# Summing the remaining fields' table rows by adding gathers instead of on VectorE, in a logic-tower kernel

## The chip, the cores and the metric

The kernel runs on one core of one Trainium2 chip. The metric is the device time of one execution in microseconds (us). Three executions of the kernel before took 537.47, 537.64 and 538.33 us, so the median is 537.64.

## The reference

A batch of 512 samples looks up eight rows of 1024 floats, one in each of eight tables (`e[:, f] = tbl_f[ids[:, f]]`). Two of the fields (`not_idx` = 2, 3) go through a two-layer "NOT" network that ends in tanh, two pairs of fields (`and_pairs` = (0,1), (2,3)) through an "AND" network and one pair (`or_pairs` = (4,5)) through an "OR" network:

```python
iv = field_vectors.at[:, not_idx, :].set(tanh(relu(x_not @ Wn1 + bn1) @ Wn2 + bn2))
and_out = relu(concat(iv[:, a], iv[:, b]) @ Wa1 + ba1) @ Wa2 + ba2      # or_out likewise
remaining = 1.0 - processed            # 1 for fields in no pair: here fields 6 and 7
z = (and_out.sum(1) + or_out.sum(1) + einsum('bfh,f->bh', iv, remaining)) / count
h = relu(concat(z, dense_ctx) @ W_top1 + b_top1); h = relu(h @ W_top2 + b_top2); y = h @ W_top3
```

Which fields are in pairs is data: the kernel works it out from the index arrays. The change is about the term with `remaining`.

## The kernel before

All products are carried in split float32: a weight or data tile is split into a rounded part (`*_hi`, a copy on ScalarE, L726 for weights) and what is left (`*_lo`, a subtraction on VectorE, L896 for weights, L909 and L1122 for data), and TensorE does three matmuls for each, with hi and lo parts (L541 to L543).

The weights come in blocks of 128 x 1024 floats (512 KB), numbered by t. Blocks 0 to 13 are the first NOT layer, 14 to 27 the second, 28 to 55 the first AND layer; these three are done by a scheme of seven products in place of eight, which needs sums of weight blocks. Blocks 56 to 71 are the OR layer (`W_OR` = 56), 72 to 87 the mixing layer of Wa2 and Wo2 (`W_MIX` = 72), and 88 on the top of the network. A block is 24 matmuls. TensorE, ScalarE and VectorE all go through the blocks in this order; a ring of three slots (`RING`) holds the split weights and data, so ScalarE may split block t when TensorE has finished t-3 (`used`), VectorE follows ScalarE (`w_hi_ready`), and TensorE waits for VectorE (`w_ready`, `x_ready`).

SyncE loads the plain weight blocks into `w_ring` (L404), also three slots, and waits for `w_ready` of the block that used the slot before. The weight sums of the seven products are made by DMAs that add to what lies in SBUF (`accum_op`): GpSimd issues them into `w_sum`, four blocks (L476), and for the fifth product (i = 4) into `w_ring` (L483). The last reader of `w_sum` is the AND layer's fourth product (i = 3), blocks 40 to 43.

GpSimd also issues all indirect DMAs (`gather`, L457). Each field slot's rows are fetched as four quarter gathers of 128 KB into one of two `nat` buffers and turned by VectorE (L970) into feature-major regions of `fld`, 24 units u at the blocks of `turn_at`; GpSimd's program order puts the quarters of the unit due at t+2 at its own step t, behind a wait for the turn of unit u-2.

The remaining fields: field rows of all eight fields are gathered again, 32 gathers of 128 rows x 4 KB (r = 0 to 31, field `r // 4`, batch tile `r % 4`), after the AND layer (L515 to L518). Each lands in one of four places in `rem_rows` (`fld[:, 2]`); from block 60 on VectorE multiplies it by the field's weight `rem_e` (0 or 1) and adds it to `rem_sum` (`fld[:, 4]`; L1094, L1098), two per block, and only then may GpSimd gather the next field into the place. The sums are then stored to DRAM and read back in another order (L528, L531; `rem_stored`, `rem_back`), turned by VectorE (`turn_rem`, L1111) at blocks 82 to 85 and added to `z_base` (`add_rem`, L1118) at 83 to 86. The NOT fields' share is weighted and added by VectorE in `weight_nots` (L1103, L1105). `make_z` (L1169) adds it all to the mixing layer's result, and waits for `rem_mixed`.

Of the kernel before, what the change touches and what calls it, by code (L numbers as in the profile page):

```python
# [17 lines left out]
Q = 4  # L18
# [30 lines left out]
def logic_tower(nc, dense, setup_ints, quarter_ids, table, Wn1, Wn2, Wa1, Wa2, Wo1, Wo2, Wt1, Wt2, bias_cols, out):  # L49
# [114 lines left out]

    REM_FIRST = 60
    N_REM = NF * BT

    with ExitStack() as ctx:
# [28 lines left out]
        def flat(v):  # L197
            return v.rearrange("p k b -> p (k b)")
# [6 lines left out]
        rows_01 = flat(fld[:, 4, 0:KH, :]).rearrange("p (t h) -> p t h", t=BT)  # L205
        rem_rows = flat(fld[:, 2, :, :]).rearrange("p (t h) -> p t h", t=BT)
        rem_sum = flat(fld[:, 4, :, :]).rearrange("p (t h) -> p t h", t=BT)
        z_base = fld[:, 0, :, :]
        top_out = fld[:, 3, 0:M2, :]
# [23 lines left out]
        rows_f = scratch(BT * 2).rearrange("p (t s) -> p t s", t=BT)  # L233
        quadrant = scratch(1)
        q_ids_i = scratch(BT * Q * NF, I32).rearrange("p (t f) -> p t f", f=NF)
        q_ids_f = scratch(BT * Q * NF).rearrange("p (t f) -> p t f", f=NF)
# [58 lines left out]
        z_ready = sem("z_ready")  # L295
        rem_used = sem("rem_used")
        rem_stored = sem("rem_stored")
        rem_back = sem("rem_back")
        rem_turned = sem("rem_turned")
        rem_mixed = sem("rem_mixed")  # L300
        mix_step = sem("mix_step")
        not_mixed = sem("not_mixed")
        tail_filled = sem("tail_filled")
# [145 lines left out]
        def _(pool):  # L449
# [35 lines left out]

            def rem_gather(f, bt):
                if f:
                    pool.wait_ge(rem_used, (f - 1) * BT + bt + 1)
                gather(rem_rows[:, bt, :], table, field_rows_i[:, bt, f:f + 1], rem_in[bt])

# [8 lines left out]
            for p in range(KP[NOT1]):  # L499
                add_to_chain(NOT1, 1, p)  # L500
            pool.wait_ge(rows_ready, 4)
            for t in range(W_OR):
# [7 lines left out]
                if t + 2 in turn_at:  # L510
                    gather_quarters(turn_at[t + 2])
            for t in range(W_OR, W_OR + KT):
                if t + 2 in turn_at:
                    gather_quarters(turn_at[t + 2])
            pool.wait_ge(used, pair(AND, 6, 3) + 1)  # L515
            for f in range(NF):
                for bt in range(BT):
                    rem_gather(f, bt)  # L518
            pool.wait_ge(turned, len(UNITS))
# [3 lines left out]
            for at in range(0, 3 * R, R):  # L523
                pool.dma_start(dense_raw[at:at + ND, :], dense).then_inc(dense_in, 16)
                pool.dma_start(dense_w_raw[at:at + ND + 1, :], Wt1[H:H + ND + 1, :]).then_inc(dense_in, 16)
            for bt in range(BT):
                pool.wait_ge(rem_used, (NF - 1) * BT + bt + 1)
                pool.dma_start(rem_dram[:, bt, :], rem_sum[:, bt, :]).then_inc(rem_stored, 16)  # L528
            pool.wait_ge(rem_stored, 16 * BT)
            for i in range(Q):  # L530
                pool.dma_start(  # L531
                    rem_rows[i * R:(i + 1) * R, :, :].rearrange("r t (g c) -> r t g c", g=Q),
                    rem_dram[:, :, i * (H // Q):(i + 1) * (H // Q)].rearrange("(g r) t c -> r t g c", g=Q),
                ).then_inc(rem_back, 16)

# [175 lines left out]
        def _(act):  # L711
# [100 lines left out]
            def split_or_x(x):  # L812
# [3 lines left out]
                act.activation(flat(x_hi[:, x % RING, :, :]), field_b(reg, slot, p), ACT.Copy).then_inc(x_hi_ready, 1)  # L816

            for k in range(2 * KT):
                t = W_OR + k
                if t == W_OR + 2:  # L820
                    finish(AND, 6)
                split_w(t)
                if k % 2 == 0:
                    split_or_x(X_OR + k // 2)

            for j, m in enumerate(ORDER):
# [55 lines left out]
        def _(dve):  # L882
# [114 lines left out]
            for bt in range(BT):  # L997
                first_lo(bt)
            dve.tensor_copy(field_rows_i[:, :, :], ids_f).then_inc(rows_ready, 1)

# [18 lines left out]
            link(dve.tensor_tensor(no_not, is_field[:, 0, :], is_field[:, 1, :], ALU.max))  # L1019
            link(dve.tensor_scalar(no_not, no_not, -1.0, 1.0, ALU.mult, ALU.add))  # L1020
            link(dve.tensor_tensor(rem_e[:, :], remains, no_not, ALU.mult))

            for a in range(2):
# [65 lines left out]

            def rem_add(r):  # L1090
                f, bt = divmod(r, BT)
                dve.wait_ge(rem_in[bt], 16 * (f + 1))
                if f == 0:
                    dve.tensor_scalar(rem_sum[:, bt, :], rem_rows[:, bt, :], rem_e[:, 0:1], None,  # L1094
                                      ALU.mult).then_inc(rem_used, 1)
                    return
                dve.wait_ge(rem_used, r - BT + 1)
                dve.scalar_tensor_tensor(rem_sum[:, bt, :], rem_rows[:, bt, :], rem_e[:, f:f + 1],  # L1098
                                         rem_sum[:, bt, :], ALU.mult, ALU.add).then_inc(rem_used, 1)

            def weight_nots(m):
                t0, t1 = flat(fld[:, 0, 2 * m:2 * m + 2, :]), flat(fld[:, 1, 2 * m:2 * m + 2, :])
                dve.tensor_scalar(t0, t0, rem_t[:, 0:1], None, ALU.mult).then_inc(mix_step, 1)  # L1103
                dve.wait_ge(mix_step, m + 1)
                dve.scalar_tensor_tensor(t0, t1, rem_t[:, 1:2], t0, ALU.mult, ALU.add).then_inc(not_mixed, 1)  # L1105

            rem_turn = flat(fld[:, 5, :, :]).rearrange("p (t k b) -> p t k b", t=BT, k=KT)

            def turn_rem(bt):
                dve.wait_ge(rem_back, 16 * Q)  # L1110
                dve.transpose(rem_turn[:, bt, :, :].rearrange("p k (g r) -> p g k r", g=Q),  # L1111
                              rem_rows[:, bt, :].rearrange("p (g c k) -> p g k c", g=Q, k=KT)).then_inc(rem_turned, 1)

            def add_rem(bt):
                dve.wait_ge(not_mixed, KT // 2)
                dve.wait_ge(rem_turned, bt + 1)
                to = z_base[:, :, bt * P:(bt + 1) * P]
                dve.tensor_tensor(to, to, rem_turn[:, bt, :, :], ALU.add).then_inc(rem_mixed, 1)  # L1118

            def split_x_plain(x, src):  # L1120
# [4 lines left out]
            for k in range(2 * KT):  # L1125
                t = W_OR + k
                split_w(t)
                if k % 2 == 0:
                    x = X_OR + k // 2
                    split_x_plain(x, field_b(reg, 6 + k // KT, k % KT // 2))  # L1130
                if t in turn_at:
                    turn(turn_at[t])
                if k == 0:
                    and_sum(0)
                if k == 3:
                    and_sum(1)
                if t >= REM_FIRST:
                    rem_add(2 * (t - REM_FIRST))
                    rem_add(2 * (t - REM_FIRST) + 1)

            for k in range(2 * KT):
                t = W_MIX + k
                split_w(t)
                if k % 2 == 0:
                    split_x_plain(X_MIX + k // 2, flat(acc[:, k // KT, k % KT:k % KT + 2, :]))
                r = 2 * (t - REM_FIRST)
                if r < N_REM:
                    rem_add(r)
                    rem_add(r + 1)
                if k in (2, 3, 4, 5):  # L1150
                    weight_nots(k - 2)
                if k in (10, 11, 12, 13):
                    turn_rem(k - 10)
                if k in (11, 12, 13, 14):
                    add_rem(k - 11)
                if k == 10:
                    dve.wait_ge(tail_hi, 2)
                    dve.tensor_tensor(tail_x[LO_X, :], dense_raw[LO_X, :], tail_x[LO_X, :].bitcast(F32),
                                      ALU.subtract).then_inc(tail_ready, 1)
                    dve.tensor_tensor(tail_w[LO_W, :], dense_w_raw[LO_W, :], tail_w[LO_W, :].bitcast(F32),  # L1160
                                      ALU.subtract).then_inc(tail_ready, 1)

            def make_z(j):
                m = ORDER[j]
                if j == 0:
                    dve.wait_ge(bias_ready, 1)
                    dve.wait_ge(rem_mixed, BT)
                dve.wait_ge(mix_done, j + 1)
                dve.scalar_tensor_tensor(z_base[:, m, :], mm[:, set_of(m), m % KH, :], mix_bias[:, m:m + 1],  # L1169
                                         z_base[:, m, :], ALU.add, ALU.add).then_inc(z_made, 1)  # L1170

# [72 lines left out]
```

## Time and profile before

| | |
|---|---|
| median of three runs | 537.64 us |
| the profiled execution's own time | 537.35 us |
| its span, first to last instruction | 535.5 us |
| TensorE matmuls busy | 528.9 us (99%), 2381 |
| VectorE busy | 396.4 us (74%) |
| ScalarE busy | 229.5 us (43%) |
| GpSimd busy | 241.2 us (45%) |
| granted TensorE clock | 1.00 throughout |
| moved by DMA | 95.64 MB, 179 GB/s on average |

The profile is one execution. Busy time is time with an instruction in the engine; matmuls are pipelined, and a row shows 390 ns for each though one starts every 227 ns. PE is TensorE, PEld its weight loads, DVE VectorE, ACT ScalarE, POOL GpSimd, SP SyncE. L1098 is line 1098 of the kernel. "<-" behind a bracketed number says what ended the engine's idle time ahead of the row. The DMA share is that of the core's 16 DMA engines; the software queue q0 holds what GpSimd issues, the hardware queue q1 what SyncE issues.

### The profile page before, as it was taken

The page shows a single profiled execution, that of the slowest core. Times are in us where ns is not written, and L with a number is a line of the kernel's source. Part 1 is how long each engine was busy: PE and PEld are TensorE (multiplying, and loading weights), DVE is VectorE, ACT ScalarE, POOL GpSimd, SP SyncE. Part 2 cuts the span into 40 slices and gives each one's busy share as a digit, 9 for nine tenths or more (in the row PEclk, how much of TensorE's full clock was granted, in tenths as well). Part 3 has the DMA queues.
Part 4 walks back from the last instruction along what each step waited for, and adds up shares of the span by engine and source line. Part 5 has one row for each costly group of instructions (what it writes and reads, how often), then busy time and mean ns, then how long its engine had stood idle before and what let it go on. Part 6 is the DMA issues. An engine that isn't in the chain of part 4 may idle for free.

```text
span 535.5 us, 6124 instructions
## 1 busy us (share of the span) xinstructions
PE 528.9 (99%) x2381; PEld 437.7 (82%) x2381; DVE 396.4 (74%) x376; ACT 229.5 (43%) x253; POOL 241.2 (45%) x195
## 2 busy tenths in 40 slices
PE   8999999899999999999999999999999999999998
PEld 8888888788888888888888888888888888888885
DVE  4869799985878798755968887867873994694742
ACT  3536345564558443535354454223232623222422
POOL 5363818048425885572543857455452640000000
DMA  6996879378495887775553545879875789432200
GB/s 181 339 275 101 157 221 220 96 129 186 122 293 170 192 177 143 149 137 106 156 159 120 178 138 159 312 255 302 304 279 195 241 293 248 137 118 80 80 0 1
DMA packets 38048, 95.64 MB, mean 179 GB/s; under 512 B 4534, under 2 KB 5174, under 8 KB 38018
## 3 DMA queue, kind: packets, MB, share of 16 engines
q0 software_dynamic: 20480, 54.74, 40.7%
q1 hardware_dynamic: 17250, 40.40, 23.1%
q8 instruction: 19, 0.31, 0.2%
q10 hardware_dynamic: 288, 0.09, 0.1%
q14 instruction: 11, 0.09, 0.1%
HBM read 93.12 MB, written 2.10 MB: 178 GB/s over the span
## 4 chain that ended last, share of the span: by engine, by line
PE 93%; DVE 4%; DMA 1%; POOL 1%; ACT 1%; issue 0%; DVEq 0%; ACTq 0%
PE mm L541 31%; PE mm L542 30%; PE mm L543 30%; PE mm L552 1%; DVE acc L958 1%; POOL fld L457 1%; DMA fld<-table,rows_i 1%; DVE w_lo L896 1%; DVE x_lo L907 0%; DVE x_lo L909 0%; DMA fld<-setup_ints 0%; DVE fld L970 0%; PE mm L706 0%; DVE fld L995 0%; DVE acc L925 0%
## 5 line engine op out<-in xcount | busy, mean ns | idle before, releaser
L541 PE MATMUL mm<-x_hi,w_hi 128*128 128x512 f32 x744 | 290.2, 390 | 2.2 <-DVE acc L958 1.6
L543 PE MATMUL mm<-x_hi,w_lo 128*128 128x512 f32 x744 | 289.5, 389 | 0.0
L542 PE MATMUL mm<-x_lo,w_hi 128*128 128x512 f32 x744 | 289.5, 389 | 0.0
L541 PEld LDWEIGHTS mm<-x_hi,w_hi 128*128 128x128 f32 x744 | 139.7, 188 | 32.6 <-DVE acc L958 2.0
L543 PEld LDWEIGHTS mm<-x_hi,w_lo 128*128 128x128 f32 x744 | 139.7, 188 | 28.9
L542 PEld LDWEIGHTS mm<-x_lo,w_hi 128*128 128x128 f32 x744 | 139.7, 188 | 28.7
L457 POOL DMA_INDIRECT nat<-table,quarter_rows x96 | 130.9, 1363 | 62.0 <-DVE fld L970 34.6
L726 ACT ACTIVATE w_hi<-w_ring 128x1024 fp32r<-128x1024 f32 x69 | 73.1, 1062 | 181.1 <-PE mm L543 174.7
L896 DVE TENSOR_TENSOR w_lo<-w_ring,w_hi 128x1024 fp32r<-128x1024 f32 x69 | 84.1, 1218 | 71.8 <-ACT w_hi L726 71.8
L457 POOL DMA_INDIRECT fld<-table,field_rows_i x32 | 45.8, 1432 | 47.6 <-DVE fld L1098 34.8
L726 ACT ACTIVATE w_hi<-w_sum 128x1024 fp32r<-128x1024 f32 x24 | 25.5, 1062 | 64.0 <-PE mm L543 48.2
L970 DVE STREAM_TRANSPOSE fld<-nat 128x1024 f32<-128x1024 f32 x24 | 51.6, 2149 | 0.0
L896 DVE TENSOR_TENSOR w_lo<-w_sum,w_hi 128x1024 fp32r<-128x1024 f32 x24 | 29.2, 1215 | 27.3 <-ACT w_hi L726 27.3
L750 ACT ACTIVATE x_hi<-fld 128x1024 fp32r<-128x1024 f32 (+1 forms) x40 | 41.9, 1049 | 7.2 <-DVE fld L934 3.2
L909 DVE TENSOR_TENSOR x_lo<-fld,x_hi 128x1024 fp32r<-128x1024 f32 x30 | 36.6, 1221 | 1.6 <-ACT x_hi L750 1.4
L476 POOL DMA_DIRECT2D w_sum<-Wn x12 | 15.6, 1296 | 47.5 <-DVE w_lo L896 28.0
L1098 DVE SCALAR_TENSOR_TENSOR fld<-fld,rem_e 128x1024 f32<-128x1024 f32 x28 | 34.7, 1279 | 0.5 <-DMA fld<-table,field_rows_i 0.5
L476 POOL DMA_DIRECT2D w_sum<-Wa x12 | 15.5, 1351 | 15.5 <-DVE w_lo L896 11.2
L770 ACT ACTIVATE acc<-acc,bias 128x512 f32<-128x512 f32 x24 | 15.3, 709 | 1.4 <-DVE acc L944 1.4
L907 DVE SCALAR_TENSOR_TENSOR x_lo<-fld,x_hi 128x1024 fp32r<-128x1024 f32 x10 | 12.2, 1222 | 4.3 <-ACT x_hi L750 4.3
L457 POOL DMA_INDIRECT fld<-table,rows_i x12 | 12.5, 1038 | 6.2 <-issue 3.3
L958 DVE TENSOR_TENSOR acc<-mm,acc 128x1024 f32<-128x1024 f32 x12 | 14.1, 1222 | 1.5 <-PE mm L543 1.4
(111 smaller groups left out, 300.6 us busy)
## 6 DMA issues: line engine op xcount, KB each, us to landing
w_ring<-Wa SPq DMA_DIRECT2D x24, 512.0 KB, 4.2
w_ring<-Wo SPq DMA_DIRECT2D x24, 512.0 KB, 4.6
w_ring<-Wn SPq DMA_DIRECT2D x16, 512.0 KB, 4.7
w_sum<-Wn POOLq DMA_DIRECT2D x12, 512.0 KB, 5.8
w_sum<-Wa POOLq DMA_DIRECT2D x12, 512.0 KB, 6.1
w_ring<-Wt SPq DMA_DIRECT2D x5, 512.0 KB, 3.4
w_sum<-Wn SPq DMA_DIRECT2D x4, 512.0 KB, 6.1
w_ring<-Wn POOLq DMA_DIRECT2D x4, 512.0 KB, 10.0
```

The source lines that it names most:

```text
L457: pool.indirect_dma_start(rows, None, tab, bass.IndirectOffsetOnAxis(ap=index, axis=0)).then_inc(signal, 16)
L476: pool.dma_start(as_pair(w_sum[:, c, :]), weight_block(n, mh, kh, p), accum_op=ALU.add).then_inc(chain_added[c], 16)
L541: pe.matmul(bank, wh, xh, start=first, stop=False, skip_group_check=True)
L542: pe.matmul(bank, wh, xl, start=False, stop=False, skip_group_check=True)
L543: return pe.matmul(bank, wl, xh, start=False, stop=last, skip_group_check=True)
L726: act.activation(w_hi[:, t % RING, :], w_source(t), ACT.Copy).then_inc(w_hi_ready, 1)
L750: act.activation(flat(x_hi[:, t % RING, :, :]), src, ACT.Copy, scale=sign).then_inc(x_hi_ready, 1)
L896: dve.tensor_tensor(w_lo[:, t % RING, :], w_source(t), w_hi[:, t % RING, :].bitcast(F32), ALU.subtract).then_inc(w_ready, 1)
L909: dve.tensor_tensor(lo, src, hi, ALU.subtract).then_inc(x_ready, 1)
L958: dve.tensor_tensor(to, banks(even(NOT1) if i == REST else bank_set(NOT1, i), 2 * h, 2), to if i in (3, 4, 6) else s, ALU.add if i in (3, ...
L970: dve.transpose(to.rearrange("p k (g r) -> p g k r", g=Q), nat[:, u % 2, :].rearrange("p (g c k) -> p g k c", g=Q, k=KT)).then_inc(turned, 1)
L1098: dve.scalar_tensor_tensor(rem_sum[:, bt, :], rem_rows[:, bt, :], rem_e[:, f:f + 1], rem_sum[:, bt, :], ALU.mult, ALU.add).then_inc(rem_us ...
```

## The change

The row indices of the remaining sum are built so that a field with `rem_e` = 0 points to an added row of zeros at the table's end (`ZERO_ROW`), and a remaining field to its own row. So the sum needs no weights: the gathers of field 0 write to `rem_sum`, now `w_sum`, and those of fields 1 to 7 add to it in the DMA (`compute_op=ALU.add`), each behind a wait for the gather of the field before in the same place (`rem_in[bt]`). The 32 gathers begin at block 44 (`REM_FIRST` = the first block of the AND layer's fifth product), one at each block of GpSimd's program until block 57, and the other 18 follow at once. The store and the reload come directly behind them, ahead of the dense loads. VectorE no longer multiplies or adds rows. `turn_rem` moves to blocks 68 to 71 and `add_rem` to 69 to 72. The weighting of the first NOT field moves to ScalarE (`make_base`, blocks 59 to 66, with the mixing bias in it), that of the second stays on VectorE (`add_not`, blocks 61, 63, 65, 67).

```diff
-    REM_FIRST = 60
+    ZERO_ROW = table.shape[0] - 1
     N_REM = NF * BT
+    REM_FIRST = pair(AND, 4, 0)
+    REM_TURN = (W_OR + 12, W_OR + 13, W_OR + 14, W_OR + 15)
+    REM_ADD = (W_OR + 13, W_OR + 14, W_OR + 15, W_MIX)
...
-        rem_rows = flat(fld[:, 2, :, :]).rearrange("p (t h) -> p t h", t=BT)
-        rem_sum = flat(fld[:, 4, :, :]).rearrange("p (t h) -> p t h", t=BT)
-        z_base = fld[:, 0, :, :]
+        rem_sum = w_sum
+        rem_nat = flat(fld[:, 4, :, :]).rearrange("p (t h) -> p t h", t=BT)
+        rem_turn = flat(fld[:, 3, :, :]).rearrange("p (t k b) -> p t k b", t=BT, k=KT)
+        z_base = fld[:, 2, :, :]
...
-            def rem_gather(f, bt):
-                if f:
-                    pool.wait_ge(rem_used, (f - 1) * BT + bt + 1)
-                gather(rem_rows[:, bt, :], table, field_rows_i[:, bt, f:f + 1], rem_in[bt])
+            def rem_gather(r):
+                f, bt = divmod(r, BT)
+                index = bass.IndirectOffsetOnAxis(ap=field_rows_i[:, bt, f:f + 1], axis=0)
+                if f == 0:
+                    pool.wait_ge(rows_ready, 4)
+                    pool.wait_ge(w_ready, pair(AND, 3, bt) + 1)
+                    pool.indirect_dma_start(rem_sum[:, bt, :], None, table, index).then_inc(rem_in[bt], 16)
+                else:
+                    pool.wait_ge(rem_in[bt], 16 * f)
+                    pool.indirect_dma_start(rem_sum[:, bt, :], None, table, index,
+                                            compute_op=ALU.add).then_inc(rem_in[bt], 16)
...
                 if t + 2 in turn_at:
                     gather_quarters(turn_at[t + 2])
-            for t in range(W_OR, W_OR + KT):
+                if t >= REM_FIRST:
+                    rem_gather(t - REM_FIRST)
+            for t in range(W_OR, W_OR + 2):
                 if t + 2 in turn_at:
                     gather_quarters(turn_at[t + 2])
-            pool.wait_ge(used, pair(AND, 6, 3) + 1)
-            for f in range(NF):
-                for bt in range(BT):
-                    rem_gather(f, bt)
+                rem_gather(t - REM_FIRST)
+            for r in range(W_OR + 2 - REM_FIRST, N_REM):
+                rem_gather(r)
+            for bt in range(BT):
+                pool.wait_ge(rem_in[bt], 16 * NF)
+                pool.dma_start(rem_dram[:, bt, :], rem_sum[:, bt, :]).then_inc(rem_stored, 16)
+            pool.wait_ge(rem_stored, 16 * BT)
+            pool.wait_ge(t_made, made[pair(AND, 6, KP[AND] - 1)])
+            pool.wait_ge(x_ready, x_count(pair(AND, 5, KP[AND] - 1)))
+            for i in range(Q):
+                pool.dma_start(
+                    rem_nat[i * R:(i + 1) * R, :, :].rearrange("r t (g c) -> r t g c", g=Q),
+                    rem_dram[:, :, i * (H // Q):(i + 1) * (H // Q)].rearrange("(g r) t c -> r t g c", g=Q),
+                ).then_inc(rem_back, 16)
...
+            def make_base(m):
+                if m == 0:
+                    act.wait_ge(bias_ready, 1)
+                    act.wait_ge(finished, 32)
+                    act.wait_ge(x_ready, x_count(pair(AND, 6, KP[AND] - 1)))
+                act.activation(z_base[:, m, :], fld[:, 0, m, :], ACT.Identity, bias=mix_bias[:, m:m + 1],
+                               scale=rem_t[:, 0:1]).then_inc(base_made, 1)
...
-            dve.tensor_copy(field_rows_i[:, :, :], ids_f).then_inc(rows_ready, 1)
...
+            step(dve.tensor_scalar(rem_rows_f, ids_f, float(-ZERO_ROW), None, ALU.add))
             link(dve.tensor_tensor(rem_e[:, :], remains, no_not, ALU.mult))
+            link(dve.tensor_tensor(rem_rows_f, rem_rows_f, rem_e[:, :].unsqueeze(1).to_broadcast([P, BT, NF]), ALU.mult))
+            dve.tensor_scalar(field_rows_i[:, :, :], rem_rows_f, float(ZERO_ROW), None, ALU.add).then_inc(rows_ready, 1)
...
+            def add_not(m):
+                dve.wait_ge(base_made, 2 * m + 2)
+                to = flat(z_base[:, 2 * m:2 * m + 2, :])
+                dve.scalar_tensor_tensor(to, flat(fld[:, 1, 2 * m:2 * m + 2, :]), rem_t[:, 1:2], to, ALU.mult,
+                                         ALU.add).then_inc(base_added, 1)
...
+            def remaining(t):
+                if t in REM_TURN:
+                    turn_rem(REM_TURN.index(t))
+                if t in REM_ADD:
+                    add_rem(REM_ADD.index(t))
...
-                dve.scalar_tensor_tensor(z_base[:, m, :], mm[:, set_of(m), m % KH, :], mix_bias[:, m:m + 1],
-                                         z_base[:, m, :], ALU.add, ALU.add).then_inc(z_made, 1)
+                dve.tensor_tensor(z_base[:, m, :], mm[:, set_of(m), m % KH, :], z_base[:, m, :],
+                                  ALU.add).then_inc(z_made, 1)
```

In VectorE's loops `rem_add` and `weight_nots` are taken out; `remaining(t)` is called at the end of each OR block and in each mixing block, `add_not` at OR blocks k = 5, 7, 9, 11.

## Rows read from the trace of the kernel before

**Rows 1.** The page: TensorE's share of the span, and the chain by engine.
```profile
PE 528.9 (99%) x2381; PEld 437.7 (82%) x2381; DVE 396.4 (74%) x376; ACT 229.5 (43%) x253; POOL 241.2 (45%) x195
...
PE 93%; DVE 4%; DMA 1%; POOL 1%; ACT 1%; issue 0%; DVEq 0%; ACTq 0%
```
**Rows 2.** TensorE's waits: us in total, times, longest.
```profile
PE mm L557 <- POOL ident L453: 1.6, 1, 1.6
PE mm L541 <- DVE acc L958: 1.6, 1, 1.6
```
**Rows 3.** Stretches of 50 us: busy us (instructions) of PE, PEld, DVE, ACT, POOL; clock; DMA share; GB/s.
```profile
150.00:200.00 50.00, 50.00 (x223) 41.40 (x222) 42.00 (x33) 29.26 (x36) 31.78 (x20) 1.00 0.80 211
...
450.00:500.00 50.00, 50.00 (x222) 41.42 (x221) 30.52 (x24) 14.28 (x15) 0.00 (x0) 1.00 0.41 128
```
**Rows 4.** The timeline, ScalarE's weight copies of blocks 68 and 71: start, duration.
```profile
383.31 1.06 ACT L726 ACTIVATE w_hi<-w_ring 128x1024 fp32r<-128x1024 f32 x1 [4.38 <-PE mm L543]
...
399.63 1.06 ACT L726 ACTIVATE w_hi<-w_ring 128x1024 fp32r<-128x1024 f32 x1 [3.43 <-PE mm L543]
```
**Rows 5.** The page's costliest groups: busy us, mean ns, idle before.
```profile
L457 POOL DMA_INDIRECT fld<-table,field_rows_i x32 | 45.8, 1432 | 47.6 <-DVE fld L1098 34.8
...
L1098 DVE SCALAR_TENSOR_TENSOR fld<-fld,rem_e 128x1024 f32<-128x1024 f32 x28 | 34.7, 1279 | 0.5 <-DMA fld<-table,field_rows_i 0.5
```
**Rows 6.** The timeline, VectorE around blocks 59, 60, 68 and 69.
```profile
336.59 2.12 DVE L970 STREAM_TRANSPOSE fld<-nat 128x1024 f32<-128x1024 f32 x1
...
340.89 1.23 DVE L896 TENSOR_TENSOR w_lo<-w_ring,w_hi 128x1024 fp32r<-128x1024 f32 x1
...
384.41 1.23 DVE L896 TENSOR_TENSOR w_lo<-w_ring,w_hi 128x1024 fp32r<-128x1024 f32 x1 [1.82 <-ACT w_hi L726]
385.55 1.22 DVE L1122 TENSOR_TENSOR x_lo<-fld,x_hi 128x1024 fp32r<-128x1024 f32 x1
...
389.85 1.23 DVE L896 TENSOR_TENSOR w_lo<-w_ring,w_hi 128x1024 fp32r<-128x1024 f32 x1 [0.69 <-ACT w_hi L726]
```
**Rows 7.** The timeline, VectorE: the last step of its setup chain, the first copy after.
```profile
22.62 0.17 DVE L1044 SCALAR_TENSOR_TENSOR mix_bias<-bias 128x8 f32<-128x8 f32 x1 [0.15 <-DVE rem_t L1041]
23.11 1.22 DVE L995 COPY fld<-mm 128x1024 f32<-128x1024 f32 x1 [0.32 <-PE mm L552]
```
**Rows 8.** The timeline, GpSimd: the last quarter gather of the last unit.
```profile
331.14 0.95 POOL L457 DMA_INDIRECT nat<-table,quarter_rows  x1 [0.30 <-issue]
```
**Rows 9.** DMA queues, 206 to 212 us (adding weight loads): packets, MB, share of 16 engines.
```profile
q0 software_dynamic: 524, 1.01, 99.2%
```
**Rows 10.** DMA queues, 40 to 46 us (one adding weight load).
```profile
q0 software_dynamic: 276, 0.53, 57.8%
```
**Rows 11.** DMA queues, 355 to 378 us (row gathers, weight loads).
```profile
q0 software_dynamic: 1153, 4.21, 56.4%
q1 hardware_dynamic: 601, 2.20, 27.1%
```
**Rows 12.** The timeline, GpSimd: the last store and the reload of the sums.
```profile
433.55 0.53 POOL L528 DMA_DIRECT2D rem_dram<-fld x1 [0.67 <-DVE fld L1098]
439.90 3.11 POOL L531 DMA_DIRECT2D fld<-rem_dram x4 [5.82 <-DMA rem_dram<-fld]
```
**Rows 13.** DMA queues, 439 to 456 us (the reload, weight loads beside it).
```profile
q0 software_dynamic: 572, 2.10, 53.7%
```
**Rows 14.** Lines L1111 and L1118: ns min/median/max, first and last start.
```profile
L1111 DVE STREAM_TRANSPOSE fld<-fld x4: 2118/2120/2124, 463.1 to 478.3; 128x1024 f32<-128x1024 f32 x4
...
L1118 DVE TENSOR_TENSOR fld<-fld x4: 1180/1181/1219, 469.8 to 484.8; 128x1024 f32<-128x1024 f32 x4
```
**Rows 15.** The timeline, TensorE's first 50 transposes.
```profile
1.62 7.40 PE L557 MATMUL mm<-ident 128*128 128x128 f32 x50 [1.62 <-POOL ident L453]
```
**Rows 16.** The stretch 6 to 8 us, columns as in rows 3.
```profile
6.00:8.00 2.00, 2.00 (x21) 2.00 (x20) 1.12 (x1) 1.79 (x2) 1.69 (x2) 1.00 0.76 196
```
**Rows 17.** The stretch 300 to 316 us, columns as in rows 3.
```profile
300.00:316.00 16.00, 16.00 (x72) 13.26 (x71) 12.73 (x11) 7.97 (x10) 11.38 (x9) 1.00 0.53 171
```

More of the change, by code:

```diff
@@ L234, in logic_tower @@
         quadrant = scratch(1)
+        rem_rows_f = scratch(BT * NF).rearrange("p (t f) -> p t f", f=NF)
         q_ids_i = scratch(BT * Q * NF, I32).rearrange("p (t f) -> p t f", f=NF)
@@ L295, in logic_tower @@
         z_ready = sem("z_ready")
-        rem_used = sem("rem_used")
         rem_stored = sem("rem_stored")
@@ L300, in logic_tower @@
         rem_mixed = sem("rem_mixed")
-        mix_step = sem("mix_step")
-        not_mixed = sem("not_mixed")
+        base_made = sem("base_made")
+        base_added = sem("base_added")
         tail_filled = sem("tail_filled")
@@ L500, in _ @@
                 add_to_chain(NOT1, 1, p)
-            pool.wait_ge(rows_ready, 4)
+            pool.wait_ge(rows_ready, 3)
             for t in range(W_OR):
@@ L525, in _ @@
                 pool.dma_start(dense_w_raw[at:at + ND + 1, :], Wt1[H:H + ND + 1, :]).then_inc(dense_in, 16)
[L526 to L534, printed above, removed]
         @block.tensor
@@ L824, in _ @@
                     split_or_x(X_OR + k // 2)
+                if 3 <= k < 3 + KT:
+                    make_base(k - 3)
             for j, m in enumerate(ORDER):
@@ L1088, in and_sum @@
                                       ALU.add).then_inc(and_made, 1)
[L1090 to L1107, printed above, removed]
+            def add_not(m):
[3 more added lines that the diff above has]
+                                         ALU.add).then_inc(base_added, 1)
             def turn_rem(bt):
@@ L1111, in turn_rem @@
                 dve.transpose(rem_turn[:, bt, :, :].rearrange("p k (g r) -> p g k r", g=Q),
-                              rem_rows[:, bt, :].rearrange("p (g c k) -> p g k c", g=Q, k=KT)).then_inc(rem_turned, 1)
+                              rem_nat[:, bt, :].rearrange("p (g c k) -> p g k c", g=Q, k=KT)).then_inc(rem_turned, 1)
             def add_rem(bt):
-                dve.wait_ge(not_mixed, KT // 2)
+                dve.wait_ge(base_added, KT // 2)
                 dve.wait_ge(rem_turned, bt + 1)
@@ L1136, in _ @@
                     and_sum(1)
-                if t >= REM_FIRST:
-                    rem_add(2 * (t - REM_FIRST))
-                    rem_add(2 * (t - REM_FIRST) + 1)
+                if k in (5, 7, 9, 11):
+                    add_not((k - 5) // 2)
+                remaining(t)
             for k in range(2 * KT):
@@ L1145, in _ @@
                     split_x_plain(X_MIX + k // 2, flat(acc[:, k // KT, k % KT:k % KT + 2, :]))
[L1146 to L1155, printed above, removed]
+                remaining(t)
                 if k == 10:
@@ L1165, in make_z @@
                 if j == 0:
-                    dve.wait_ge(bias_ready, 1)
                     dve.wait_ge(rem_mixed, BT)
                 dve.wait_ge(mix_done, j + 1)
-                dve.scalar_tensor_tensor(z_base[:, m, :], mm[:, set_of(m), m % KH, :], mix_bias[:, m:m + 1],
-                                         z_base[:, m, :], ALU.add, ALU.add).then_inc(z_made, 1)
+                dve.tensor_tensor(z_base[:, m, :], mm[:, set_of(m), m % KH, :], z_base[:, m, :],
+                                  ALU.add).then_inc(z_made, 1)
             def split_z(j):
@@ L1226 @@
         "quarter_ids": by_run,
-        "table": np.concatenate(tables).reshape(-1, H_TILES, P).transpose(0, 2, 1).reshape(-1, H_TILES * P),
+        "table": np.concatenate(tables + [np.zeros_like(tbl_0[:1])]).reshape(-1, H_TILES, P).transpose(0, 2, 1).reshape(-1, H_TILES * P),
         "Wn1": np.reshape(L0_rec_Wn1, (2, H_TILES // 2, 2, P // 2, -1)).transpose(2, 1, 3, 0, 4).reshape(H_TILES * P, -1),
```

## The prediction

> **What bounds the kernel now.** I read the page's shares and chain first: TensorE is busy for 99% of the span and holds 93% of the chain [rows 1]. Then TensorE's waits: the two longest are 1.6 us each and lie before 101 us [rows 2]. Then the table by stage: from 150 to 500 us, in seven rows, TensorE is busy for 50.00 of every 50 us with 222 or 223 matmuls in each, whether VectorE is busy 42.0 or 30.5 us beside it [rows 3]. A block t of weights (24 matmuls) takes 5.44 us: ScalarE's weight copies, each released by the end of the block three before, start at 383.31 for block 68 and at 399.63 for block 71, three blocks later [rows 4]. So work taken off VectorE or GpSimd in the OR and mixing layers can gain next to nothing; the change can only matter where something comes so late that TensorE runs dry.
>
> **Part by part.**
> *VectorE, late.* 28 multiply-adds of 1279 ns (34.7 us busy) go [rows 5], with four scalings of 0.7 us at the remaining rows and four at the NOT fields. All of it ran in VectorE's spare time: ahead of w_lo of blocks 68 and 69 it had waited 1.82 and 0.69 us for ScalarE [rows 6]. Worth 0. The four NOT additions (same form as [rows 5]) stand at blocks 61 to 67, one per 5.44 us; ScalarE gets eight 512-column copies at blocks 59 to 66 of some 0.7 us, where it idles 3.4 or 4.4 us before each weight copy [rows 4]. Hidden by the two to three blocks of lead. make_z loses the bias but keeps its size: 0.
>
> *VectorE, setup.* One small step is removed and three are added, two net; a small operation is 0.17 us, some 0.2 with the link to the next, and partly overlapped where nothing links, so about 0.3 us. The chain ends ahead of the first row copy, which then still waited 0.32 us for TensorE [rows 7]. Cost 0 to 0.1; I take 0.
>
> *GpSimd, blocks 44 to 57.* Fourteen row gathers are laid between the quarter gathers, one per block, at 1.3 to 2.3 us of GpSimd each (1.43 busy [rows 5] and 0.3 issue [rows 8]). The tightest place is u=23: the last of its four quarter gathers was issued at 331.14 [rows 8], and now stand behind two more row gathers, so their data comes some 3 to 6 us later, about 338. VectorE turned it at 336.59 and began w_lo of block 60 at 340.89 [rows 6], for TensorE at 350.5 (nine blocks before 399.5). Queued behind that late turn are one block's splits; the 7 us of lead cover it: 0.
>
> *The adding gathers.* This is the term that decides. Four gathers write, 28 add to what is in SBUF. No row shows an adding gather. The nearest rows are the adding weight loads, of the same 512 KB: in 206 to 212 us, where nothing else moved, the software queue filled 99.2% of the 16 engines with 1.01 MB, 3.1 us for 0.524 MB [rows 9]; alone, 57.8% of 6 us, 3.5 us [rows 10]. A plain row gather costs 56.4% of 23 us for 4.21 MB, 1.61 us, and a weight load 27.1% of 23 us for 2.20 MB, 1.48 us [rows 11]. So the engines spend about twice the time on an added byte. The adding loads move 2 KB packets, the gathers 4 KB; I take 2.9 us, between 1.61 (as if adding were free) and 3.5.
>
> From 336 us (u=23 landed) 19 row gathers are left, r = 13 to 31, all adding. GpSimd can issue one in 1.9 us, so the engines set the pace. SyncE's weight loads take 1.48 of each 5.44 us, 27%; 73% is left. Until 390 us that is 39.3 us of engine time, 13.6 gathers; then SyncE's loads stop (below), and the other 5.4 take 15.7 us: all worked off at 405.7, landed at about 407.
>
> Then store and reload: the last store was issued at 433.55, the first reload at 439.90 [rows 12], 6.3 us. The reload is 53.7% of 17 us, 9.1 us of the engines [rows 13], with some 2 us of latency: 11.3 without weight loads beside it and perhaps 14 with them. So `rem_back` is complete at 407 + 0.3 + 6.3 + 11.3 = 425.
>
> *The moved wait.* `turn_rem(0)` now stands at block 68, where VectorE arrives at 386.8 (w_lo 384.41, x_lo 385.55 to 386.77 [rows 6]). Queued behind this wait on VectorE is w_lo of block 69, for which TensorE comes at 399.5 [rows 4]; also ScalarE's ring (it can go two blocks on) and SyncE, which frees its ring by w_lo. The turn is 2.12 us [rows 14] and w_lo 1.23, with 0.1 to signal, so the wait must end by 399.5 - 3.45 = 396.05. In the old order it stood at block 82, fourteen blocks later. It ends at 425: TensorE stands for 425 - 396.05 = 28.9 us. After it VectorE needs turn 2.1, addition 1.2 [rows 14], w_lo and x_lo 2.4 between blocks 69 and 70, 5.7 against 5.44: 0.3 us more. Afterwards nothing is late, and nothing is given back, since TensorE has no other idle time to close.
>
> *The restart.* The first 50 transposes, after TensorE had stood, took 7.40 us [rows 15], where the rate of 6 to 8 us, 21 in 2 us, gives 4.8 [rows 16]: 2.6 us lost, though the granted clock is given as 1.00. The one longer wait inside the kernel, 1.6 us [rows 2], is too short to compare with 29 us. I take 2.6 us, between 0 and 5.4 (one block at 1.2 GHz in place of 2.4).
>
> The Trainium skill, "TensorE: Matmul & The Clock Gate", Part 1, says that an array that has stood idle begins at half of its 2.4 GHz; by it, too, some microseconds are lost at the restart; the granted clock of this trace doesn't show it, the count of transposes fits.
>
> Sum: 28.9 + 0.3 + 2.6 = +31.8 us on the profiled 537.35 (a span of 535.5 and 1.85 around it), 569.2; on the median of 537.64, which is 0.3 higher, 569.4. I say 569.
>
> **Rivals.**
> *A. Not slower: adding is nearly free.* The reload is in time if the last gather has landed by 376.5, given some 20 us behind it: 39.3 x 0.73 / 19 = 1.5 us or less per gather. For it: a plain gather takes 1.61, close to that, and the packets are larger. Against: rows 9 and 10. At 1.61 exactly the gathers are done at 378, the reload at 400, and the stall is 4 us: 541.6. Below 1.5: 537.6 with VectorE simply emptier. A gain above 0.2% has no place to come from: between 150 and 500 us TensorE is never idle [rows 3], and the change touches little outside that stretch. Chance 8% for no change, 8% for a stall of up to 10 us.
> The Trainium skill, "DMA: Bandwidth & Descriptors", Anatomy of one DMA, fits a GpSimd transfer as 2.0 us plus its bytes at 436 GB/s. By it an added 512 KB would be 1.2 us of transfer, the gathers would be paced by issue (19 x 1.9 = 36 us) and the time would be rival A's, 537.6. Rows 9 and 10 speak against it, with 3.1 and 3.5 us.
> *B. The stall, with another price.* At 2.2 us per gather 17.9 are done by 390, the rest at 392.5, reload at 412: stall 16, time 556. At 3.5: 11.2 by 390, the rest at 417, reload 436.5, stall 40: 581. The forecast's own case is all of 2.2 to 3.5, 72%.
> *C. The zero row is slow.* Fields 0 to 5 are paired, so 24 of 32 gathers now fetch one and the same 4 KB row 128 times; before they fetched scattered rows. If that doubles the price of the 11 such gathers left after 336, it adds 11 x 2.9 = 32 us: about 601. Nothing in the profile shows it, for or against. 7%.
> *D. Quarter data late.* If the row gathers in front delay u=18 to 23 by over 7 us each, VectorE's turns and then TensorE stall from block 50 on, a few us each, 5 to 15 in all, on top of the forecast (575 to 584), since the gathers keep their distance. In 300 to 316 us the engines were busy to 53% [rows 17], and three adding gathers in 16 us bring 54% more: just full. 3%; its time lies in the range.
>
> **How the numbers follow.** The likeliest is the forecast, 569. The range reaches down to 547 (1.8 us per gather: 19 x 1.8 / 0.73 = 47 us, done at 383; reload near 404, stall 8, and a part of the restart) and up to 585 (3.5 us, with half a block of clock more), leaving out A's lower half and C. About 0.2% (1.1 us) is what a measurement of this kernel can tell from no change. Slower: 72 + 8 (A's short stall) + 7 (C) + 3 (D) = 90%; same 8; faster 2, for a way that I have overlooked.
>
> **What would show it.** VectorE's `fld<-fld` transpose at the new `turn_rem` should be preceded by a wait of about 38 us that ends with `fld<-rem_dram`; TensorE should wait for w_lo of block 69 some 29 us once, near 399.5. The window 336 to 390 should show the software queue at about 73% with only 130 GB/s or so in it, and row gathers landing after 12 us or more with four under way. The last store should be issued near 407. Wrong if the adding gathers move at 250 GB/s or more (rival A), if those of fields 6 and 7 are much faster than those before them (C), or if TensorE's first gap lies before 390 us (D).

## The result, and the profile after

The changed kernel took 569.63 us, the median of four executions (568.48 to 570.52), beside 537.56 us of the kernel before in the same session. The ratio is 1.060, 95% interval 1.058 to 1.062: 32 us slower. The forecast was 569, slower. The ratios and intervals here and below are worked out from the single executions, not as quotients of the medians given, and leave out one execution, of experiment 6 (545.93 us), that lay over 1.5% above the fastest of its kernel.

The profile page of the changed kernel: span and shares, then the slices (40 slices of 14.2 us, busy tenths; PEclk is the granted clock in tenths of full speed), then the chain by engine.

```profile
span 568.6 us, 6076 instructions
...
PE 533.3 (94%) x2381; PEld 440.5 (77%) x2381; DVE 357.2 (63%) x342; ACT 234.9 (41%) x261; POOL 251.7 (44%) x195
...
PE   8999999999999999999999999999307999999998
...
PEclk9999999899999999999999999999756999999999
...
PE 59%; DMA 15%; DVE 11%; POOL 10%; issue 4%; ACT 1%; DVEq 0%; ACTq 0%; POOLq 0%
```

VectorE has 39 us less to do (396.4 before, 357.2 now), and TensorE's share fell from 99 to 94% [rows 1]. The slices show one hole, from 398 to 440 us. The chain that ended last has lost a third of TensorE to DMA, VectorE and GpSimd. The waits, sorted by length, name the hole (engine, line, tile, who ended it: us in total, times, longest):

```profile
DVE fld L1128 <- DMA fld<-rem_dram: 37.3, 1, 37.3
...
PE mm L557 <- DVE w_lo L923: 27.6, 1, 27.6
...
POOL w_sum L501 <- DMA w_sum<-table,field_rows_i: 21.8, 14, 2.4
...
DVE fld L997 <- DMA nat<-table,quarter_rows: 11.3, 4, 6.5
```

VectorE waits once for 37.3 us for the reloaded sums, and TensorE once for 27.6 us for a w_lo that stands behind that wait. GpSimd waits 14 times for the adding gather of the field before. The last line was not there before: VectorE waits for quarter data. VectorE's timeline at the place:

```profile
387.28 1.23 DVE L923 TENSOR_TENSOR w_lo<-w_ring,w_hi 128x1024 fp32r<-128x1024 f32 x1 [3.02 <-ACT w_hi L742]
388.42 1.22 DVE L1145 TENSOR_TENSOR x_lo<-fld,x_hi 128x1024 fp32r<-128x1024 f32 x1
426.92 2.00 DVE L1128 STREAM_TRANSPOSE fld<-fld 128x1024 f32<-128x1024 f32 x1 [37.28 <-DMA fld<-rem_dram]
428.85 1.18 DVE L923 TENSOR_TENSOR w_lo<-w_ring,w_hi 128x1024 fp32r<-128x1024 f32 x1
```

and GpSimd's around it (the last gather, the last store, the first reload):

```profile
398.71 1.54 POOL L501 DMA_INDIRECT w_sum<-table,field_rows_i  x1 [1.25 <-DMA w_sum<-table,field_rows_i]
...
408.71 0.53 POOL L535 DMA_DIRECT2D rem_dram<-w_sum  x1 [2.08 <-DMA w_sum<-table,field_rows_i]
413.57 0.73 POOL L540 DMA_DIRECT2D fld<-rem_dram  x1 [4.33 <-DMA rem_dram<-w_sum]
```

The price of an adding gather comes from the queue rows of 390 to 405 us, where the weight loads end and from 401 on the first two stores begin, and of 360 to 390, beside weight loads (packets, MB, share of the 16 engines):

```profile
q0 software_dynamic: 784, 2.88, 96.7%
```
```profile
q0 software_dynamic: 1194, 4.34, 72.6%
q1 hardware_dynamic: 1015, 3.71, 32.9%
```

15 x 0.967 / 2.88 x 0.524 = 2.64 us of all engines per 512 KB, and 30 x 0.726 / 4.34 x 0.524 = 2.63. In 390 to 401, ahead of the stores, it was 93.6% for 2.04 MB, 2.64 again. A plain gather had cost 1.61 [rows 11].

**The balance of the two profiled executions** (568.6 - 535.5 = 33.1 us): TensorE's stand before block 69, 27.6; the restart behind it, 2.4 (measured below); 2.2 at 98 to 106 us, where TensorE stood 0.4 us longer than before and the clock then fell for some 3 us in this execution; 0.4 ahead of block 60 behind late quarter data (the quarters of the last unit). That is 32.6; 0.5 lies in small shifts.

### The profile page after: what moved, and what is told of

It is laid out like the page before. It is cut to its first block, busy times and chain, and to the rows that moved or that the text cites. A ratio compares the mean times of both kernels' runs of the same rounds, so it can differ in the third digit from the quotient of the medians.

```text
span 568.6 us, 6076 instructions
## 1 busy us (share of the span) xinstructions
PE 533.3 (94%) x2381; PEld 440.5 (77%) x2381; DVE 357.2 (63%) x342; ACT 234.9 (41%) x261; POOL 251.7 (44%) x195
## 4 chain that ended last, share of the span: by engine, by line
PE 59%; DMA 15%; DVE 11%; POOL 10%; issue 4%; ACT 1%; DVEq 0%; ACTq 0%; POOLq 0%
PE mm L557 19%; PE mm L558 19%; PE mm L559 19%; DMA w_sum<-table,field_rows_i 11%; POOL nat L462 6%; POOL w_sum L501 2%; DMA fld<-rem_dram 2%; DVE w_lo L923 2%; DVE acc L985 1%; DVE fld L997 1%; DVE x_lo L936 1%; DMA w_sum<-Wn 1%; PE mm L568 1%; DMA rem_dram<-w_sum 1%; POOL fld L462 1%
## 5 line engine op out<-in xcount | busy, mean ns | idle before, releaser
L557 PE MATMUL mm<-x_hi,w_hi 128*128 128x512 f32 x744 | 292.0, 392 | 30.8 <-DVE w_lo L923 27.6
L559 PEld LDWEIGHTS mm<-x_hi,w_lo 128*128 128x128 f32 x744 | 140.7, 189 | 29.6
L462 POOL DMA_INDIRECT nat<-table,quarter_rows x96 | 128.0, 1334 | 48.2 <-issue 27.0
L501 POOL DMA_INDIRECT w_sum<-table,field_rows_i x28 | 53.2, 1899 | 26.0 <-DMA w_sum<-table,field_rows_i 21.8
L997 DVE STREAM_TRANSPOSE fld<-nat 128x1024 f32<-128x1024 f32 x24 | 51.8, 2158 | 11.3 <-DMA nat<-table,quarter_rows 11.3
L481 POOL DMA_DIRECT2D w_sum<-Wn x12 | 15.4, 1288 | 48.7 <-DVE w_lo L923 29.6
L1128 DVE STREAM_TRANSPOSE fld<-fld 128x1024 f32<-128x1024 f32 x4 | 8.4, 2093 | 37.3 <-DMA fld<-rem_dram 37.3
L857 ACT ACTIVATE acc<-mm,bias 128x512 f32<-128x512 f32 x8 | 4.9, 699 | 40.9 <-PE mm L559 40.9
```

The costliest lines, as they stand in the source:

```text
L462: pool.indirect_dma_start(rows, None, tab, bass.IndirectOffsetOnAxis(ap=index, axis=0)).then_inc(signal, 16)
L481: pool.dma_start(as_pair(w_sum[:, c, :]), weight_block(n, mh, kh, p), accum_op=ALU.add).then_inc(chain_added[c], 16)
L501: pool.indirect_dma_start(rem_sum[:, bt, :], None, table, index, compute_op=ALU.add).then_inc(rem_in[bt], 16)
L557: pe.matmul(bank, wh, xh, start=first, stop=False, skip_group_check=True)
L559: return pe.matmul(bank, wl, xh, start=False, stop=last, skip_group_check=True)
L997: dve.transpose(to.rearrange("p k (g r) -> p g k r", g=Q), nat[:, u % 2, :].rearrange("p (g c k) -> p g k c", g=Q, k=KT)).then_inc(turned, 1)
```

## The experiments

Each run stands beside the kernel before on the same chip (537.3 to 537.6 us in the median). "The changed kernel" is the one above.

**1. Gathers that write in place of adding.**

```diff
-                    pool.indirect_dma_start(rem_sum[:, bt, :], None, table, index,
-                                            compute_op=ALU.add).then_inc(rem_in[bt], 16)
+                    pool.indirect_dma_start(rem_sum[:, bt, :], None, table, index).then_inc(rem_in[bt], 16)
```

> All 32 row gathers write in place of adding (so each sum holds field 7's row only; everything else as changed). Theory (the adding gathers keep the DMA engines busy for about 2.7 us each against 1.6 for a plain one, and so the reload comes too late for the wait at block 68): gathers follow each other in about 2.2 us beside the weight loads, the last lands near 380, the reload near 402, TensorE stands for at most 6 us; 538 to 546 us. Rival 1 (what matters is the number of gathers and their issue on GpSimd, not the adding): still above 560. Rival 2 (the turn is early for any gathers and store-reload is the cost): above 550.

545.59 us, ratio 1.016 (1.013 to 1.019). The same waits, bytes and order, and 24 us of the 32 are gone. The waits and GpSimd's last store and first reload:

```profile
PE mm L556 <- DVE w_lo L922: 4.5, 1, 4.5
...
DVE fld L1127 <- DMA fld<-rem_dram: 14.1, 1, 14.1
```
```profile
383.12 0.53 POOL L534 DMA_DIRECT2D rem_dram<-w_sum  x1 [3.34 <-DMA w_sum<-table,field_rows_i]
389.09 0.72 POOL L539 DMA_DIRECT2D fld<-rem_dram  x1 [5.43 <-DMA rem_dram<-w_sum]
```

The last store is issued 25.6 us sooner, and the stand of TensorE shrinks by 23.1. In 350 to 372 us the software queue moved 5.58 MB at 69.2%, 1.43 us per gather:

```profile
q0 software_dynamic: 1534, 5.58, 69.2%
```

So the adding is what costs. The other part of the reading holds too: even gathers that don't add come back too late for block 68, by 4.5 us.

**2. The turns back at blocks 82 to 85, gathers still adding.**

```diff
-    REM_TURN = (W_OR + 12, W_OR + 13, W_OR + 14, W_OR + 15)
-    REM_ADD = (W_OR + 13, W_OR + 14, W_OR + 15, W_MIX)
+    REM_TURN = (W_MIX + 10, W_MIX + 11, W_MIX + 12, W_MIX + 13)
+    REM_ADD = (W_MIX + 11, W_MIX + 12, W_MIX + 13, W_MIX + 14)
```

> The changed kernel with turn_rem and add_rem at mixing blocks 10 to 14 again (blocks 82 to 86), the adding gathers left as they are. Theory (the only loss of size is VectorE's wait at block 68, with w_lo of block 69 queued behind it, and the restart after it): no stall near 400, 537.5 to 540.5 us, the gathers then landing a little later (near 412) since the weight loads go on. Rival (crowded DMA engines and late quarter data cost TensorE in themselves, or only move the stall): 543 us or more, with waits of TensorE of several us elsewhere.

540.83 us, ratio 1.0055 (1.003 to 1.008): outside my interval by 0.3 us, and between theory and rival. The large stand is gone, but TensorE waits elsewhere, in block 60, and VectorE for quarter data:

```profile
PE mm L557 <- DVE x_lo L1145: 3.8, 1, 3.8
```
```profile
347.74 2.14 DVE L997 STREAM_TRANSPOSE fld<-nat 128x1024 f32<-128x1024 f32 x1 [8.96 <-DMA nat<-table,quarter_rows]
```

The turn of the last unit, at 336.59 before [rows 6], now starts at 347.74, and the splits queued behind it use up the lead. The stretches behind that gap show a second loss (columns as in rows 3):

```profile
354.00:356.00 2.00, 1.46 (x5) 1.27 (x6) 2.00 (x3) 0.00 (x0) 1.83 (x1) 0.83 1.02 193
356.00:358.00 2.00, 2.00 (x6) 1.54 (x6) 2.00 (x3) 0.00 (x0) 1.45 (x1) 0.50 1.03 184
...
360.00:362.00 2.00, 2.00 (x11) 1.65 (x10) 0.00 (x0) 0.00 (x0) 0.94 (x1) 1.00 1.03 270
```

The granted clock is 0.50 in 356 to 358, and 6 matmuls are recorded in 2 us, where one every 227 ns makes 9. Gap and slow restart together are the 5.7 us between this profile's span, 541.2, and that of before.

**3. All gathers at real rows.** (All eight fields are summed, also those in pairs.)

```diff
-            dve.tensor_scalar(field_rows_i[:, :, :], rem_rows_f, float(ZERO_ROW), None, ALU.add).then_inc(rows_ready, 1)
+            dve.tensor_scalar(field_rows_i[:, :, :], ids_f, 0.0, None, ALU.add).then_inc(rows_ready, 1)
```

> The changed kernel with every gather at its field's real row, none at the row of zeros (so all eight fields are summed, also those in pairs). Theory (an added byte costs the same wherever it comes from): 568.5 to 570.5 us, gathers in the same rhythm of 3.6 us. Rival (128 reads of one 4 KB row at a time are slow, or fast): 2.0 us or less per gather and below 560 if that row is the cost; above 575 if it helps.

568.13 us, ratio 1.058 (1.054 to 1.062). In 350 to 380 us the software queue moved 4.62 MB at 77.4%, 2.63 us per gather, as at the row of zeros:

```profile
q0 software_dynamic: 1266, 4.62, 77.4%
```

For adding gathers, reading one 4 KB row 128 times at a time costs nothing and saves nothing. (Plain gathers were not compared in this way.)

**4. Six fields gathered in place of eight.**

```diff
-    N_REM = NF * BT
+    NR = 6
+    N_REM = NR * BT
...
-                index = bass.IndirectOffsetOnAxis(ap=field_rows_i[:, bt, f:f + 1], axis=0)
+                g = f + NF - NR
+                index = bass.IndirectOffsetOnAxis(ap=field_rows_i[:, bt, g:g + 1], axis=0)
...
-                pool.wait_ge(rem_in[bt], 16 * NF)
+                pool.wait_ge(rem_in[bt], 16 * NR)
```

> The changed kernel without the gathers of fields 0 and 1, whose rows are zeros: 24 gathers in place of 32, 20 of them adding, the output unchanged. Theory (time = end of the last gather + store and reload, 3.0 to 3.6 us per gather at that place): the last lands near 384, the reload is back near 403, TensorE stands for some 4 us and its clock holds; 542 to 546 us. Rival (store, reload or another wait sets the end): above 550. Rival (a fixed delay): 569.

546.82 us, ratio 1.019 (1.015 to 1.022); 0.8 over my interval. TensorE stood 4.8 us, as worked out, but its clock did not hold: it was 0.83 in 400 to 404 and 0.50 in 404 to 408 us. Eight gathers fewer took 22.8 us off the stand, 2.85 us each. So its length goes with the number of adding gathers, with the store and the reload as a fixed part behind them; a fixed delay alone would have left it as it was.

**5. TensorE kept at work while it waits.** (260 transposes overwrite one accumulating bank.)

```diff
+                if t == W_OR + 13:
+                    keep_warm(260)
                 pe.wait_ge(w_ready, t + 1)
```

> The changed kernel with 260 transposes of the identity put on TensorE between blocks 68 and 69, some 25 us of work in the 27.6 us where it stood (they overwrite one accumulating bank, so the output is lost). Theory (standing costs a restart at half clock on top of the stall, about 2.5 us): the granted clock stays at 1.00 near 430 us and the time falls by 2 to 3 us against the changed kernel. Rival (the restart costs nothing, the clock row is only a label): same time within 1 us.

571.86 us, ratio 1.062 (1.057 to 1.067); the changed kernel in the same session took 570.17 (experiment 8). So the time did not fall; that part of the expectation failed. In this profile the reload was back only at 432.8 us, against 425.6 in experiment 8: gathers and quarters had fallen behind already before 360. What the restart costs can still be read from the end of the awaited w_lo to the end of the span: 138.6 us in the changed kernel, 138.7 in experiment 3, 138.5 in experiment 8, and 136.2 here. The clock rows agree; first here, then the changed kernel:

```profile
432.00:436.00 4.00, 2.76 (x26) 2.52 (x24) 3.21 (x3) 0.00 (x0) 0.00 (x0) 1.00 0.01 5
436.00:440.00 4.00, 3.96 (x17) 3.30 (x18) 4.00 (x3) 0.00 (x0) 0.00 (x0) 1.00 0.37 131
```
```profile
432.00:436.00 4.00, 4.00 (x12) 3.13 (x11) 4.00 (x5) 0.00 (x0) 0.00 (x0) 0.58 0.33 113
436.00:440.00 4.00, 4.00 (x20) 3.29 (x19) 4.00 (x4) 0.00 (x0) 0.00 (x0) 1.00 0.21 82
```

By this stretch of the profiles the restart costs 2.4 us; the execution times are too far apart to show it. That this execution was behind earlier has two parts in its trace. Its clock fell twice before, near 102 us and, behind a stand of 2.0 us, near 345 us (0.53 in 346 to 348); after the first fall GpSimd issued a row gather at 289.95 that experiment 8 has at 288.10. And three quarter gathers between 320 and 346 us took GpSimd 4.0 to 4.3 us each, so that the last one was issued at 347.28, against 340.37 in experiment 8. Why those three took so long stays open. The executions of this kernel spread over 6 us and those of experiment 8 over 5, where the kernel before spreads over 1.8.

**6. All row gathers behind the quarter gathers, turns at 82 to 85.**

```diff
-                if t >= REM_FIRST:
-                    rem_gather(t - REM_FIRST)
...
-                rem_gather(t - REM_FIRST)
-            for r in range(W_OR + 2 - REM_FIRST, N_REM):
+            for r in range(N_REM):
```
(with the edit of experiment 2)

> All 32 row gathers, still adding, behind the last quarter gathers (none at blocks 44 to 57), and the turns and additions at blocks 82 to 86 as before. Theory (what the late turn alone still lost, 3.2 us, comes from quarter gathers that stand behind adding gathers on GpSimd and in its queue, so that VectorE's turn at block 59 waits): no wait of VectorE for quarter data over 1 us, TensorE without a gap after 102 us, 537.2 to 538.6 us; gathers done near 440. Rival (the adding traffic costs TensorE by itself, through late weight loads or shared memory): 540 us or more, as with the late turn alone.

543.54 us in the median, ratio 1.009 (1.0055 to 1.012), but in two groups: four executions at 537.7 to 540.0, six at 543.2 to 545.9. The profiled one (span 538.2) has no late quarter data to harm TensorE, and a new wait of ScalarE that ends at 464.06, behind which TensorE stood for 2.0 us ahead of block 81:

```profile
ACT tail_x L877 <- DMA nat<-Wt: 12.9, 1, 12.9
```

The dense loads stand behind the reload on GpSimd, the gathers end later in this order, and ScalarE waits for the dense loads with the weight copies behind it. So the expectation failed, for a reason that neither theory had named, and the next run takes it away. The profiled execution is one of the four faster ones; what the six others lost, no trace shows.

**7. The same, dense loads ahead of the stores.**

```diff
+            pool.wait_ge(turned, len(UNITS))
+            pool.memset(dense_raw, 1.0).then_inc(tail_filled, 1)
...
             for bt in range(BT):
                 pool.wait_ge(rem_in[bt], 16 * NF)
                 pool.dma_start(rem_dram[:, bt, :], rem_sum[:, bt, :]).then_inc(rem_stored, 16)
```
(the whole block of memsets and dense loads moves up)

> As the gathers behind the quarters, with the dense loads issued ahead of the stores of the sums instead of behind the reload. Theory (what that kernel still lost was ScalarE's wait for the dense loads, 12.9 us near block 80, with the weight splits queued behind it): no wait of TensorE after 102 us, 537.0 to 538.5 us in all executions, the same as before within 0.2%. Rival (adding traffic beside the weight loads costs TensorE by itself): 540 us or more, or executions spread over 5 us or more as in that run.

537.51 us over 11 executions (536.50 to 538.68), ratio 1.0002 (0.9991 to 1.0013): no difference from before. The stretches (columns as in rows 3):

```profile
350.00:400.00 50.00, 50.00 (x222) 41.39 (x222) 20.30 (x17) 18.16 (x20) 27.16 (x15) 1.00 1.06 255
400.00:450.00 50.00, 50.00 (x222) 41.24 (x221) 15.75 (x14) 18.66 (x23) 23.09 (x24) 1.00 1.00 268
```

The DMA engines are busy for the whole 100 us, VectorE for 36 us of them (in the order of before 73), and TensorE has no gap. In this order adding traffic doesn't cost TensorE anything by itself, and neither does the emptier VectorE give anything.

**8. The changed kernel once more; and the turns at blocks 72 to 75.**

> The changed kernel once more, on the chip of the other three. Theory: 567.5 to 570.5 us, TensorE standing for 26 to 29 us before block 69. The clock fell for 3 us after the gap near 99 us in the first profile of it; if the change causes that, it falls again here, if not, the granted clock is 1.00 there.

570.17 us (568.04 to 573.25), ratio 1.0625 (1.058 to 1.067), TensorE stood 26.6 us before block 69, and 1.9 us before block 60 behind late quarter data. Near 100 us the granted clock was 1.00.

```diff
-    REM_TURN = (W_OR + 12, W_OR + 13, W_OR + 14, W_OR + 15)
-    REM_ADD = (W_OR + 13, W_OR + 14, W_OR + 15, W_MIX)
+    REM_TURN = (W_MIX, W_MIX + 1, W_MIX + 2, W_MIX + 3)
+    REM_ADD = (W_MIX + 1, W_MIX + 2, W_MIX + 3, W_MIX + 4)
```

> The changed kernel with turn_rem at blocks 72 to 75 and add_rem at 73 to 76. Theory (stall = return of the reload minus the last moment for the block, which moves by 5.44 us a block, while the return moves from 427 to 431 or so as the weight loads go on): TensorE stands for 8 to 12 us near 425, 548 to 554 us. Rival (the stall moves along with the turn and keeps its size): 565 us or more.

551.93 us, ratio 1.029 (1.026 to 1.032).

```profile
PE mm L557 <- DVE w_lo L923: 10.6, 1, 10.6
```
```profile
431.23 2.01 DVE L1128 STREAM_TRANSPOSE fld<-fld 128x1024 f32<-128x1024 f32 x1 [13.28 <-DMA fld<-rem_dram]
```

The last moment at which the wait may end moved by 4 x 5.44 = 21.8 us, the return of the reload from 425.6 to 431.2, that is by 5.6; 26.6 - 21.8 + 5.6 = 10.4, and 10.6 was measured.

## Why the prediction held, step by step

The mechanism, the place and the size of the loss were as forecast; several terms of the sum were off, and the two largest of these cancelled. That is luck: with its own begin and the measured price, the sum would have had a stand of some 24 us, and with its own price and the measured begin one of some 33.5.

- **No gain from VectorE's 35 us.** Held. Experiment 7 has all of that saving, at 1.0002.
- **The wait at block 68 decides.** Held: moved back, the stand is gone (experiment 2), moved by four blocks, it shrinks as worked out (experiment 8).
- **The price of an adding gather.** Mis-sized: taken as 2.9 us, between 1.61 and 3.5, measured 2.63. The adding weight loads gave 3.1 [rows 9], beside other packet sizes; that the 4 KB packets make the difference is likely and not shown. In 336 to 390 us the software queue had 77.8% and 8.12 MB, 150 GB/s (forecast 73% and 130), the last quarters among them.
- **When the 19 last gathers begin.** Mis-sized, the other way: I had r = 13 work from 336 us; it was issued at 342.30. The step that failed is the delay of u=23: I had counted two row gathers ahead of its quarters, 3 to 6 us. In the changed kernel GpSimd waited for a turn for the last time at 294.52, and between there and the last quarter, at 341.05, stood six row gathers, 14.3 us with their issue; the old order had 4.26 us of idle time there that took up a part of them. So the last quarter was issued 9.9 us later than before [rows 8].

```profile
294.52 1.70 POOL L462 DMA_INDIRECT nat<-table,quarter_rows  x1 [2.06 <-DVE fld L997]
...
341.05 0.95 POOL L462 DMA_INDIRECT nat<-table,quarter_rows  x1 [0.30 <-issue]
342.30 1.57 POOL L501 DMA_INDIRECT w_sum<-table,field_rows_i  x1 [0.30 <-issue]
```

  The longer issue of an adding gather, 1.90 + 0.3 us in the mean where I had counted 1.43 + 0.3, isn't shown to be the cause. With plain gathers (experiment 1) the same two instructions came at nearly the same time; there one of the six row gathers took 4.92 us, so single issues scatter more than the means differ.

```profile
340.13 0.95 POOL L462 DMA_INDIRECT nat<-table,quarter_rows  x1 [0.30 <-issue]
341.39 0.94 POOL L501 DMA_INDIRECT w_sum<-table,field_rows_i  x1 [0.30 <-issue]
```

  By the prediction's own sum, 19 gathers at 0.27 less each save 5.1 us, and the begin 6.3 us later takes away 73% of that in engine time, 4.6: the last store was issued at 408.71, and I had written near 407.
- **Store and reload.** 4.9 us to the first reload (forecast 6.3), 13.4 us from there to VectorE's start (11.3): 426.9 against 425.
- **The stand.** 28.9 forecast, 27.6 measured, since TensorE itself came to block 69 some 2.9 us later than in the profile before.
- **The restart.** 2.6 forecast, 2.4 measured (experiment 5). My proxy, the first transposes, was near it, but the rule that I gave for short stands failed: for rival A and for six fields I had left the restart out, and after 4.5 and 4.8 us the clock fell too, and after 3.8.
- **Rival A** (adding nearly free). Out. An adding gather took 2.63 us of all engines. The rule of the Trainium skill that stood beside this rival ("DMA: Bandwidth & Descriptors", Anatomy of one DMA: 2.0 us and the bytes at 436 GB/s) gives 1.2 for the bytes, and the measurement decides against it here. (The prediction's limit of 1.5 us per gather takes the 73% twice, as 39.3 us are already 73% of the time until 390; until 376.5 there are 40.5 x 0.73 = 29.6 us of engine time, 1.56 for each of 19.)
- **Rival C** (the row of zeros). Out, by experiment 3.
- **Rival D** (late quarter data). I had costed it at nothing in the sum, and that was wrong: where adding gathers stood ahead of its quarters, the last unit was turned at 344.5 to 350.4 us, 6 to 12 us later than the 338 that I had, and the lead did not cover it. By the prediction's own sign, a gap of TensorE before 390 us, D came true in small: 0.4 us in the profile of the changed kernel, 2.2 in experiment 3, 0.6 in experiment 4, 2.0 and a restart in experiment 5, 1.9 in both profiles of experiment 8, none with plain gathers (experiment 1). In experiment 2 it was 3.8 us and a restart, which together are all that this profile lost.
- The clock's fall at 102 to 106 us, 2.2 us of the profiled difference, was in no part of the forecast. It also came in experiment 5 (0.57), and not in the other eight profiles of changed orders. TensorE had stood 2.0 and 1.9 us ahead of it there, and 1.5 to 2.1 us in the others. That the change causes it isn't shown; it was not pursued.

On the restart the Trainium skill, "TensorE: Matmul & The Clock Gate", Part 1, has an idle array begin at 1.2 GHz, and the traces agree, with a granted clock of 0.50 directly behind each stand of 3.8 us or more. The rows of the first 8 us of the kernel before say 1.00, though its first transposes were slow.

## What to carry to other kernels

The sums cost nothing on an engine that is not the bound (experiment 7 takes them off it and gains nothing); moved into the DMA engines such work is not free, if something with a deadline waits at the end of that queue. Cost a DMA by what it does: 512 KB that is added took 2.6 us of all sixteen engines, 512 KB that is only written 1.4 to 1.6. When work gets faster or moves forward, leave its consumer where it was until the profile shows the data there: an early wait in an in-order engine holds up everything behind it (here one turn, moved forward by 14 blocks, cost some 30 of the 32 us, and at its old place, with quarter gathers and dense loads ahead in the queue, nothing was lost).

## What the runs showed that I had not expected

- TensorE's clock fell to 0.50 behind every stand of 3.8 us or more, in seven profiles. Behind the sixteen stands of 1.5 to 2.2 us it fell three times, each time behind one of 1.9 or 2.0 us. A fall behind one of the long stands cost 1.6 to 2.5 us on top of the stand.
- The issue of an adding gather takes GpSimd longer than that of a plain one: 1.54 us at least and 1.90 in the mean, against 0.93 at least and 1.43 in the mean.
- From 294 to 348 us GpSimd waited for nothing, so the length of its own instructions set when the last quarters were issued. That holds for plain gathers too (experiment 1). Whether the crowded DMA queue lengthened those instructions isn't shown.

The groups of GpSimd's gathers in the changed kernel (busy us, mean ns, idle before):

```profile
L462 POOL DMA_INDIRECT nat<-table,quarter_rows x96 | 128.0, 1334 | 48.2 <-issue 27.0
...
L501 POOL DMA_INDIRECT w_sum<-table,field_rows_i x28 | 53.2, 1899 | 26.0 <-DMA w_sum<-table,field_rows_i 21.8
```

The quarter gathers keep their 1.33 us in the mean (1.36 before); only the adding ones are dearer than the row gathers of [rows 5].
